# A loop of twelve groups in the first stage, written out as straight code

## The diff under test

The loop over passes of twelve groups is replaced by 168 groups written out, on all four engines that had it. The operations, their order and their waits are the same; counts and addresses in them become constants. TensorE's wait for the one-hot table, which was made for the first 16 chunks only, is now made where a chunk needs a further piece. The second stage keeps its loop.

```diff
-A_PRO = 16
-A_UN = 12
-A_IT = (SINGLE - A_PRO) // A_UN
-A_END = A_PRO + A_UN * A_IT
...
             def chunk_weights(n):
-                if n.i is None and n.at < A_PRO:
-                    pe.wait_ge(onehot_ready, (n.at + 1) * P // TROW + 1)
+                if n.at > 0 and pieces_of(n.at) > pieces_of(n.at - 1):
+                    pe.wait_ge(onehot_ready, pieces_of(n.at))
                 slot_weights(ea, 0, n)
...
+def pieces_of(n):
+
+    return -(-(n + 1) * P // TROW)
...
     def run(eng):
-        for k in range(A_PRO):
-            chunks(Idx(k), Idx(k))
-        with eng.Fori(0, A_IT) as i:
-            for v in range(A_UN):
-                chunks(Idx(A_PRO + v, i), Idx(A_PRO + v, i))
-        for k in range(A_END, SINGLE):
+        for k in range(SINGLE):
             chunks(Idx(k), Idx(k))
         for k in range(PAIRED):
             chunks(Idx(SINGLE + k), Idx(SINGLE + 2 * k), 2)
```

More of the change, by code:

```diff
@@ L61 @@
 SUM_BANKS = (1, 4, 5, 6)
-assert P_PRO + 8 * P_IT == NCH and A_END + 7 < NG and A_END <= SINGLE and SINGLE + PAIRED + ALONE == NG + 1
-assert TROW * TYPE_PIECES == SLOTS and TYPE_PIECES <= A_PRO
+assert P_PRO + 8 * P_IT == NCH and SINGLE + PAIRED + ALONE == NG + 1
+assert TROW * TYPE_PIECES == SLOTS
 A_LEAD = 3
@@ L71, with __init__ @@
 class Idx:
-    def __init__(self, at, i=None, by=A_UN):
+    def __init__(self, at, i=None, by=8):
         self.at, self.i, self.by = at, i, by
@@ L1341, in past @@
     return g.i is None and g.at > NG
-def past_chunks(n):
-    return n.i is None and n.at >= NCH
+def pieces_of(n):
+    return -(-(n + 1) * P // TROW)
 def phase_a(step):
```

## The computation

```python
def rgcn_layer(x, src, dst, edge_type, W, root, bias):
    N, d = x.shape
    xj = x[src]
    out0 = x @ root + bias

    def body(out, inputs):
        r, Wr = inputs
        mask = (edge_type == r).astype(x.dtype)
        s = jax.ops.segment_sum(xj * mask[:, None], dst, num_segments=N)
        cnt = jax.ops.segment_sum(mask, dst, num_segments=N)
        h = s / jnp.maximum(cnt, 1.0)[:, None]
        hb = h.reshape(N, NUM_BLOCKS, d // NUM_BLOCKS)
        out = out + jnp.einsum('nbi,bio->nbo', hb, Wr).reshape(N, d)
        return (out, None)
    out, _ = jax.lax.scan(body, out0, (jnp.arange(R), W))
    return out

h = jax.nn.relu(rgcn_layer(x, edge_index, edge_type, W1, root1, bias1))
y = _layernorm(x + rgcn_layer(h, edge_index, edge_type, W2, root2, bias2), axis=-1)
```

## The kernel as it stood

| what | before |
|---|---|
| median of 3 runs (lowest to highest) | 2528.82 us (2526.06 to 2531.33) |
| the profiled execution's own time | 2539.07 us |
| its span | 2536.9 us |
| mean granted clock of TensorE | 0.977 |
| busy: PE, DVE, ACT, POOL | 94%, 90%, 74%, 62% |
| chain that ended last | PE 72%, issue 11%, POOL 7%, DVE 5% |
| instructions in the span | 53572 |
| instruction queues q14 and q8 | 0.89 MB and 0.34 MB |
| longest issue in PEld's or POOL's waits, 200 to 300 us | 0.3 us |
| DMA share 560 to 680, 680 to 800, 800 to 920 us | 0.62, 0.82, 0.69 |

### One profiled run, no edit

One profiled execution on the slowest core, in us unless ns is written; L12 is line 12 of the kernel. 1 busy time (PEld: TensorE's weight loads), 2 busy tenths in 40 slices (PEclk: granted clock), 3 DMA queues, 4 the chain that ended last, 5 costly groups with the idle time before them and its releaser, 6 DMA issues.

```text
span 2536.9 us, 53572 instructions
## 1 busy us (share of the span) xinstructions
PE 2372.5 (94%) x13864; PEld 1975.4 (78%) x13864; DVE 2289.2 (90%) x5593; ACT 1888.8 (74%) x4364; POOL 1572.4 (62%) x1614
## 2 busy tenths in 40 slices
PE   1699999999998999999999999989999999999998
PEld 1477877877876788888878788768888888888886
DVE  6799989988987889989989999979999999999997
ACT  0488988988987889889889889856656565666565
POOL 0456656656654566566566566547777777777775
PEclk8899999999999999999999999999999999999999
DMA  6487655655778756556556556545555555555442
GB/s 123 104 250 214 195 171 183 194 175 179 190 162 152 173 175 197 173 175 198 174 173 198 175 181 197 189 141 153 153 153 150 151 151 150 147 147 144 138 127 61
DMA packets 229850, 420.65 MB, mean 166 GB/s; under 512 B 48642, under 2 KB 153346, under 8 KB 229448
## 3 DMA queue, kind: packets, MB, share of 16 engines
q1 hardware_dynamic: 177656, 323.30, 43.6%
q0 software_dynamic: 51200, 94.10, 13.0%
q10 hardware_dynamic: 864, 2.01, 0.6%
HBM read 248.54 MB, written 181.85 MB: 170 GB/s over the span
## 4 chain that ended last, share of the span: by engine, by line
PE 72%; issue 11%; POOL 7%; DVE 5%; DMA 2%; ACT 2%; SPq 0%; ACTq 0%; DVEq 0%; POOLq 0%
PE psum L1168 16%; PE psum L1154 15%; PE psum L1294 14%; PE psum L1327 7%; PE psum L1180 5%; PE psum L1137 4%; PE psum L1318 3%; POOL slot_ix L521 3%; PE psum L1191 2%; POOL work L521 2%; PE psum L1308 2%; PE psum L1281 2%; PE psum L1283 2%; POOL work L575 1%; DMA xg<-in_x 1%
## 5 line engine op out<-in xcount | busy, mean ns | idle before, releaser
L1168 PE MATMUL psum<-root_hi,ht_lo 128*128 128x256 f32 x1568 | 494.4, 315 | 57.4 <-ACT psum L653 57.2
L565 POOL TENSOR_TENSOR work<-work 128x512 f32<-128x512 f32 x200 | 207.5, 1037 | 481.3 <-DVE work L1005 481.3
L1005 DVE SCALAR_TENSOR_TENSOR work<-work,psum 128x1024 f32<-128x1024 f32 x400 | 485.7, 1214 | 11.6 <-issue 11.0
L1168 PE MATMUL psum<-root_hi,ht_hi 128*128 128x256 f32 x1568 | 441.1, 281 | 0.0
L1168 PE MATMUL psum<-root_lo,ht_hi 128*128 128x256 f32 x1568 | 440.9, 281 | 0.0
L673 ACT ACTIVATE zg<-zg,nb_d,rs_d 128x256 f32<-128x256 f32 (+1 forms) x784 | 425.9, 592 | 1.1 <-DVE nb_d L872 1.0
L1168 PEld LDWEIGHTS psum<-root_hi,ht_lo 128*128 128x128 f32 x1568 | 297.9, 190 | 134.7 <-ACT psum L653 63.2
L1294 PE MATMUL psum<-root_sb,work 128*128 128x256 f32 x1600 | 380.5, 381 | 3.8 <-ACT work L766 3.8
L841 DVE TENSOR_TENSOR zg<-psum,xg 128x512 f32<-128x512 f32 x392 | 267.5, 682 | 80.3 <-issue 52.5
L1154 PE MATMUL psum<-xt_hi,root_lo 128*128 128x512 f32 (+1 forms) x784 | 316.7, 404 | 18.2 <-DVE xt_lo L832 14.7
L1294 PEld LDWEIGHTS psum<-root_sb,work 128*128 128x128 f32 x1600 | 289.7, 191 | 35.3 <-ACT work L766 4.0
(11 more groups left out here) (115 smaller groups left out, 5551.7 us busy)
## 6 DMA issues: line engine op xcount, KB each, us to landing
xg<-in_x SPq DMA_DIRECT2D x195, 512.0 KB, 4.2
out_y<-zg SPq DMA_DIRECT2D x195, 512.0 KB
src_rows<-work SPq DMA_DIRECT2D x200, 128.0 KB
agg<-work SPq DMA_DIRECT2D x200, 128.0 KB
work<-src_rows SPq DMA_DIRECT2D x200, 128.0 KB, 2.1
work<-agg SPq DMA_DIRECT2D x200, 128.0 KB, 2.1
trow<-typ_slots SPq DMA_DIRECT2D x16, 600.0 KB, 5.8
work<-in_x,src_sb POOLq DMA_INDIRECT x200
```

Source lines behind the costliest of these rows:

```text
L565: nc.gpsimd.tensor_tensor(four[:, :, 0:2], four[:, :, 0:2], four[:, :, 2:4], ALU.add).then_inc(ea.half, 1)
L1005: nc.vector.scalar_tensor_tensor(out_ap, four, scalar, w_ap, op, ALU.mult).then_inc(e.prod, 1)
L1168: last = nc.tensor.matmul(psum[0:m, ZB, a * D:(a + 1) * D], part[:, b, j, t * m:(t + 1) * m], root[:, j, :], start=False, stop=(a == 1 and ...
```

## A guess before measuring

TensorE was taken to set the pace where the change acts; 13 jumps x 5.2 = 68 us off 2528.8 gave 2461 us, up to 92 us off with irregular stalls. Predicted: 2459 us, 2436 to 2482 us in 8 cases of 10.

## Timing with the edit

The kernel now needs 2.7% less time.

| | before | after |
|---|---|---|
| median | 2528.91 us (2526.06 to 2531.33, 4 runs) | 2459.58 us (2456.12 to 2462.68, 4 runs) |
| profiled execution | 2539.07 us, span 2536.9 us | 2456.12 us, span 2454.3 us |
| mean granted clock | 0.977 | 0.989 |
| instructions in the span | 53572 | 50444 |
| reciprocal at the start of the first group with two chunks | 1598.92 us | 1517.28 us |

The ratio is 0.9726, with an interval of 0.9707 to 0.9745: 69 us faster. The profiled execution of before was 10 us above its median, so the two traces differ by more than the medians do. Nearly all of what they differ by, 1598.92 - 1517.28 = 82 of 83 us, is in the first stage.

What follows compares the result with a forecast made beforehand.

Steps and rivals of the forecast that it cites:

- 13 jumps of 5.2 us: First stage's loop: each removed jump back typically costs 5.2 us, 95.46 us less twelve groups at 7.52 us; 68 us in all.
- The two parts of a jump: At each jump back: about 3 us of standstill, the rest of 5.2 us from slower pace behind it, clock 0.67.
- The irregular part: First stage's loop: about 23 of 85 us, in three longer passes with high DMA share; not counted on.
- whose time it was: At the jumps: about 3 us of issue with no engine waiting for another; all removed time lies on TensorE.
- The cost of feeding straight code: 168 written-out groups, every engine but GpSimd: feeding fresh instructions adds nothing.
- The rival: Written-out groups: straight code stalls about every ten groups, 17 x 5.2 - 68 = +20 us, 2550 us; slower by over 0.2%: 0.07.

## Review

### Why the prediction was right, and which step of it was wrong

The main cause: VectorE's jump back over a body of 378 instructions. At each of 13 jumps VectorE stood still, mostly for about 3 us, while its code was fetched again (with its loop the instruction queue took 109 packets, with straight code 75), ScalarE and TensorE waited for its first add, and TensorE's clock was low for some microseconds behind it. With VectorE alone written out, and the other three engines still looping, the kernel took 2460.36 us, against 2530.64 us before and 2459.58 us with all four written out.

- **The size was right.** Forecast were 13 jumps of 5.2 us, a typical pass of 95.46 us less twelve groups of 7.52 us, so 68 us; measured were 69 us. The pace of a steady group stayed at 7.52 us.
- **The two parts of a jump were right.** Each jump was taken as about 3 us of standstill plus about 2 us from a slow clock. VectorE's gaps at the 13 jumps add up to 49.1 us in the trace of before (eleven of 2.96 to 3.59 us, then 5.19 and 8.60 us). Behind the first jump the granted clock was 0.67, between 1.2 and 2.4 GHz, after some 3 us in which TensorE had stood idle; with the change it is 1.00 there, the level of 2.4 GHz. Behind the jump at 1108 us eighteen matmuls took 4.62 us, where the same ones took 2.77 us ahead of it, so the slow pace cost 1.85 us in them.
- **The irregular part was left out of the sum, and the medians agree, partly by luck.** The prediction did not count on 23 us in longer passes. Some 7 of them were VectorE's own dearer jumps (5.19 and 8.60 us where the typical one is about 3.2 us), which the change removes as well, and the traced execution did lose 82 us in the first stage, 14 more than the sum. But it had been 10 us slower than the median; the medians moved by 69 us. How much of the irregular part a typical execution has is not known, as no other one was traced.
- **The step that failed: whose time it was.** The prediction said that at each jump no engine waits for another, and put all of the removed time on TensorE. The trace shows otherwise: VectorE goes on 3.5 to 9.1 us after its branch back, each other engine within 0.3 us of its own. At 1108 us TensorE's first six matmuls of the new pass and ScalarE's first copy came without a gap, VectorE's first add came 3.04 us late, ScalarE then waited 3.12 us and TensorE 2.75 us for what hangs on it. Written out on the other three engines alone, the change is worth nothing: with VectorE alone looping the kernel took 2544.33 us, 0.55% more than before, and with VectorE alone written out 2460.36 us. The sum survived only since the length of the pass, from which it was taken, holds the standstill whoever causes it.
- **What was missing: why that engine.** The prediction priced a jump as such. It has no fixed price. With VectorE's body cut to 285 instructions (the statistics of three of four rows left out) the kernel took 2443.90 us looped and 2445.96 us written out: 13 jumps for nothing, each with VectorE going on within 0.3 us. With ScalarE's body grown from 281 to 557 instructions, six jumps cost some 22 to 27 us where thirteen had cost nothing (2487.11 against 2460.36 us). With 24 groups a pass on all engines, six jumps cost 7.6 us each, as ScalarE and TensorE then stood still too, TensorE for 4.16 to 7.95 us.
- **The cost of feeding straight code was rightly put at nothing.** Fetching fresh code for 168 groups on four engines caused no wait by issue of VectorE, ScalarE or TensorE over 0.3 us between 240 and 1510 us. The rival, a stall of 5.2 us in every ten groups (2550 us), did not come.

The Trainium skill, page "Runtime: NRT & Kernel Launch", section "Instruction fetch mechanics", states that an engine's instruction memory holds 32 KiB, 512 instructions (128 KiB, 2048 instructions, for TensorE), that it is refilled in blocks of 256, and that a taken branch whose target lies outside of the two blocks at hand has to wait for a fetch, while sequential code is streamed ahead. The runs agree in the main: 281 and 285 instructions were jumped back over with no gap, 378, 557 and 750 with gaps of 2.46 to 8.60 us, TensorE's 1245 without one and its 2484 with gaps of 4.16 to 7.95 us. That 378, which is below 512, already pays would fit two blocks that do not line up with the loop. This is not shown: no run moved a loop's start alone, and in the run with the short body of 285 the start had moved as well, by some 110 instructions. For ScalarE the start stayed, and its length alone made the difference.

### What to carry to other kernels

- Where a loop's passes are longer than its groups add up to, look at the loop's own line in the trace, for each engine the time from its branch to the first instruction of the next pass, and at its first operation there: an engine that goes on late, with idle time ended by "issue", is the one to write out or to shorten; the others wait for it. Here one engine of four was the whole gain, 70 us.
- Count the instructions of a loop's body on each engine, waits and register work among them. Fewer and longer passes can be a bad trade: twice the body brought two more engines to a standstill, and 13 jumps less 7 gave back 25 of 70 us only. Write it out entirely, or keep it short.
- A chain's share of "issue" does not measure such stalls. It rose from 11% to 26% with the change, while the stalls went away: the view of waits shows them, and so do the rows of the loop's own line.

### What the runs showed of the hardware that I had not expected

- A jump back over up to 285 instructions on VectorE or ScalarE left no gap in the trace, and the engine went on within 0.3 us of its branch. Over 378 it left about 3 us, but 5.19 us where the DMA share was 0.82 (680 to 800 us) and 8.60 us behind it (800 to 920 us, 0.69), against 0.62 from 560 to 680 us.
- With VectorE alone looping, its gaps were 3.54 to 5.39 us, against mostly 3.0 to 3.6 us when all four looped, and the kernel was 14 us slower than before. The instruction queue q14 then took 139 packets in place of 109, as the other engines' straight code came over it too; whether that is the cause was not tested.
- With VectorE's short body looped, q14 took fewer instruction packets than with the same written out, 41 against 64, and with its long body more, 109 against 75.
- TensorE's branch back took 0.2 us over a body of 1245 instructions (weight loads among them) and 5.2 to 9.7 us over one of 2484, while SyncE went on within 0.3 us over bodies of 95 and 182.
